# New preparation of the weights ahead of the first pair, and 28 transposes of the identity during the first transfers

## The edit

The weights at plus and minus 1 and 2 are no longer combined first and transposed afterwards. TensorE multiplies four natural taps with scaled identities (`mix`, 256 columns wide), adds them in PSUM and so has two transposed blocks at once (`mix_wave`). Only the points at plus and minus 0.5 keep combined taps, which VectorE makes alone. Plain blocks are turned by `transpose` in place of a matmul with the identity. The low parts come from VectorE (`split_wave`: PSUM less the high part) in place of the subtraction on TensorE and ScalarE's second copy. Order, waves and banks of the beginning are new. Besides, TensorE transposes the identity 28 times into a bank that nothing reads, as soon as the identity is there.

```diff
--- before.py
+++ after.py
@@ -56,10 +56,17 @@
         return 2 * a + 1
 
 
-    W16 = 4
-    FIRST = {minus(0): 0, plus(0): 8, minus(1): 12, plus(1): 16, minus(2): 20, plus(2): 24, INF: 28}
+    UNIT, W16, DOUBLE, HALVED, INF_TAPS = 0, 8, 9, 17, 28
     FROM_CONV, FROM_NMP, FROM_X = range(3)
-    GATE = {FROM_X: 5, FROM_NMP: 32, FROM_CONV: 35}
+    GATE = {FROM_X: 25, FROM_NMP: 32, FROM_CONV: 35}
+
+    def point_block(v, g):
+        if g == 4:
+            return W16
+        if v == INF:
+            return INF_TAPS + g
+        return (UNIT, DOUBLE, HALVED)[v // 2] + 2 * g + (1 if v % 2 == 0 else 0)
+
     GATE_R, GATE_Z, GATE_N = range(3)
     BLOCKS = 38
...
@@ -151,8 +157,8 @@
         adjT = [sb(f"adjT{k}", [P, BP, 512]) for k in range(2)]
         hidden = sb("hidden", [P, 2, T])
 
-        u_nat = [tile[:, k, :].rearrange("o (i g) -> o i g", g=4) for tile in (hidden, expd, amask) for k in range(2)]
-        tap_parts = [[tile[:, k, :].rearrange("o (i g) -> o i g", g=4) for k in range(2)] for tile in adjT]
+        u_nat = [amask[:, k, :].rearrange("o (i g) -> o i g", g=4) for k in range(2)]
+        tap_even, tap_odd = (adjT[1][:, k, :].rearrange("o (i g) -> o i g", g=4) for k in range(2))
         xc_hi = sb("xc_hi", [P, T], F32R)
...
@@ -164,9 +170,6 @@
         n_t = sb("n_t", [P, T])
         d = sb("d", [P, T])
         yT = sb("yT", [P, T])
-
-        quarter2, quarter3, half_even, half_odd, odd_halved = (
-            tile[:].rearrange("o (i g) -> o i g", g=4) for tile in (r_t, z_t, d, n_t, u))
         st = sb("st", [P, 2 * TILES, 6])
         mean = sb("mean", [P, 2 * TILES])
         half = sb("half", [P, 2 * TILES])
@@ -176,6 +179,10 @@
         shift = sb("shift", [P, 2 * TILES])
         neg_mean = sb("neg_mean", [P, 2 * TILES])
         x1 = sb("x1", [P, TILES, D])
+
+        mix_x1 = x1[:].rearrange("c t f -> c (t f)")
+        mix = ((yT[:, P:3 * P], yT[:, 0:2 * P], yT[:, P:3 * P], yT[:, 0:2 * P]),
+               (yT[:, P:3 * P], u[:, 0:2 * P], mix_x1[:, 0:2 * P], mix_x1[:, 2 * P:4 * P]))
         h_hi = sb("h_hi", [P, T], F32R)
         h_lo = sb("h_lo", [P, T], F32R)
...
@@ -345,8 +348,9 @@
         TAIL_LN2 = [PAIRS + BP + 1 + k for k in range(BP)]
 
 
-        WAVES = [(CV, 0, 4), (GNH, 4, 4), (GR, 8, 4), (GZ, 12, 4), (GR, 16, 4), (GZ, 20, 4), (GR, 24, 4),
-                 (A1, 28, 4), (GR, 32, 3), (A1, 35, 3)]
+        WAVES = [(DA, UNIT, 4), (CV, W16, 1), (DB, UNIT + 4, 4), (A1, DOUBLE, 4), (GZ, DOUBLE + 4, 4),
+                 (GZ, HALVED, 4), (GR, HALVED + 4, 4), (GZ, GATE[FROM_X], 3), (GR, INF_TAPS, 4),
+                 (A1, GATE[FROM_NMP], 3), (GR, GATE[FROM_CONV], 3)]
         assert sum(n for _, _, n in WAVES) == BLOCKS
 
...
@@ -450,11 +452,6 @@
 
             pool.wait_ge(bn_var, 1)
             pool.tensor_tensor(bn_r[:], bn_t[:], minus_half[:, 0:2], ALU.pow).then_inc(bn_rsqrt, 1)
-
-            taps = conv2_nat[:, :, 0:16].rearrange("o i (g b) -> o i g b", b=4)
-            pool.wait_ge(quarters, 1)
-            pool.tensor_tensor(half_odd, taps[:, :, :, 1], quarter3, ALU.add).then_inc(half_terms, 1)
-            pool.tensor_tensor(half_even, taps[:, :, :, 0], quarter2, ALU.add).then_inc(half_terms, 1)
             pool.wait_ge(bn_ready, 1)
...
@@ -505,10 +502,6 @@
 
             pool.wait_ge(rows_loaded, 16 * 4)
             build_lr(0)
-            pool.wait_ge(half_terms, 2)
-            pool.wait_ge(half_scaled, 1)
-            pool.tensor_tensor(u_nat[minus(2)], half_even, odd_halved, ALU.subtract).then_inc(half_ready, 1)
-            pool.tensor_tensor(u_nat[plus(2)], half_even, odd_halved, ALU.add).then_inc(half_ready, 1)
             pool.wait_ge(gin_loaded, 16 * 2)
             pool.tensor_copy(gin1_hi[:], gin1[:]).then_inc(gin_hi_ready, 1)
             pool.wait_ge(gin_hi_ready, 1)
...
@@ -680,54 +673,36 @@
                 act.activation(w_hi[:, first:first + blocks, :], ps[:, bank, 0:blocks * P], ACT.Copy)\
                     .then_inc(w_hi_ready, 1)
 
-            def copy_rest(n):
-                bank, first, blocks = WAVES[n]
-                act.wait_ge(w_rest, n + 1)
-                act.activation(w_lo[:, first:first + blocks, :], ps[:, bank, 0:blocks * P], ACT.Copy)\
-                    .then_inc(w_split, 1)
-
-            taps = conv2_nat[:, :, 0:16].rearrange("o i (g b) -> o i g b", b=4)
-            act.wait_ge(conv2_loaded, 16)
-            act.activation(quarter3, taps[:, :, :, 3], ACT.Copy, scale=0.25)
-            act.activation(quarter2, taps[:, :, :, 2], ACT.Copy, scale=0.25).then_inc(quarters, 1)
             act.wait_ge(conv1_turned, 1)
             act.activation(conv1_hi[:], ps[:, GZ, 0:P], ACT.Copy).then_inc(conv1_hi_ready, 1)
             copy_x(0)
             act.wait_ge(vecs_turned, 1)
             act.activation(cols[:], ps[:, CV, 0:VECS], ACT.Copy).then_inc(cols_ready, 1)
+            copy_wave(0)
             copy_x(1)
             act.wait_ge(bn_ready, 1)
             act.wait_ge(pads_ready, 1)
             first_conv_out(0)
-            copy_wave(0)
-            act.wait_ge(half_terms, 1)
-            act.activation(odd_halved, half_odd, ACT.Copy, scale=0.5).then_inc(half_scaled, 1)
-            first_conv_out(1)
+            copy_wave(1)
             act.wait_ge(msgse_turned, 1)
             act.activation(msgse[:, 0:P + 3], ps[:, GZ, 0:P + 3], ACT.Copy).then_inc(msgse_ready, 1)
-            copy_wave(1)
-            copy_rest(0)
+            first_conv_out(1)
             copy_wave(2)
             v_first(0, 0)
...
@@ -821,21 +791,11 @@
                 dve.tensor_tensor(x_lo[k % RING][:], ps[:, turn_bank(k), :], x_hi[k % RING][:].bitcast(F32),
                                   ALU.subtract).then_inc(x_ready, 1)
 
-            def weight_parts(a):
-
-                alpha = ALPHAS[a]
-                taps = conv2_nat[:, :, 0:16].rearrange("o i (g b) -> o i g b", b=4)
-                dve.scalar_tensor_tensor(tap_parts[a][0], taps[:, :, :, 2], alpha ** 2, taps[:, :, :, 0],
-                                         ALU.mult, ALU.add)
-                dve.scalar_tensor_tensor(tap_parts[a][1], taps[:, :, :, 3], alpha ** 2, taps[:, :, :, 1],
-                                         ALU.mult, ALU.add).then_inc(tap_terms, 1)
-
-            def weights_at(v):
-                a = v // 2
-                even, odd = tap_parts[a]
-                dve.wait_ge(tap_terms, a + 1)
-                dve.scalar_tensor_tensor(u_nat[v], odd, ALPHAS[a] if v == plus(a) else -ALPHAS[a], even,
-                                         ALU.mult, ALU.add).then_inc(u_ready, 1)
+            def split_wave(n):
+                bank, first, blocks = WAVES[n]
+                dve.wait_ge(w_hi_ready, n + 1)
+                dve.tensor_tensor(w_lo[:, first:first + blocks, :], ps[:, bank, 0:blocks * P],
+                                  w_hi[:, first:first + blocks, :].bitcast(F32), ALU.subtract).then_inc(w_split, 1)
 
             def padded(tile, at, n=2):
                 return tile[:, at:at + 4 * VN].rearrange("c (j s) -> c j s", s=4)[:, :, 0:n]
...
@@ -1017,17 +977,30 @@
                                   x1b[:, ts], ALU.add).then_inc(y2_ready, 1)
 
 
+            dve.wait_ge(ident_ready, 1)
+            for at, c in ((0, -1.0), (P, 1.0), (2 * P, 1.0)):
+                ins = dve.tensor_scalar(yT[:, at:at + P], ident[:], c, None, ALU.mult)
+            ins.then_inc(mix_ready, 1)
+            for tile, at, c in ((u, 0, -2.0), (u, P, 2.0)):
+                dve.tensor_scalar(tile[:, at:at + P], ident[:], c, None, ALU.mult)
+            for at, c in ((0, 4.0), (P, 4.0), (2 * P, -8.0), (3 * P, 8.0)):
+                ins = dve.tensor_scalar(mix_x1[:, at:at + P], ident[:], c, None, ALU.mult)
+            ins.then_inc(mix_ready, 1)
+
+
+            taps = conv2_nat[:, :, 0:16].rearrange("o i (g b) -> o i g b", b=4)
             dve.wait_ge(conv2_loaded, 16)
-            weight_parts(0)
+            dve.scalar_tensor_tensor(tap_even, taps[:, :, :, 2], 0.25, taps[:, :, :, 0], ALU.mult, ALU.add)
+            dve.scalar_tensor_tensor(tap_odd, taps[:, :, :, 3], 0.25, taps[:, :, :, 1],
+                                     ALU.mult, ALU.add).then_inc(tap_terms, 1)
             dve.wait_ge(conv1_hi_ready, 1)
             dve.tensor_tensor(conv1_lo[:], ps[:, GZ, 0:P], conv1_hi[:].bitcast(F32), ALU.subtract)\
                 .then_inc(conv1_split, 1)
-            weights_at(minus(0))
             split_x(0)
             dve.wait_ge(cols_ready, 1)
             bn = cols[:, 0:8].rearrange("c (n k) -> c n k", n=2)
             dve.tensor_scalar(bn_t[:], bn[:, :, 0], BN_EPS, None, ALU.add).then_inc(bn_var, 1)
-            weights_at(plus(0))
+            split_wave(0)
             dve.wait_ge(bn_rsqrt, 1)
             dve.tensor_tensor(bn_scale[:], bn[:, :, 1], bn_r[:], ALU.mult).then_inc(bn_scaled, 1)
             dve.wait_ge(bn_scaled, 1)
...
@@ -1216,32 +1203,35 @@
                 bank, first, blocks = WAVES[n]
                 for k in range(blocks):
```

(207 more changed lines are left out.)

14 lines of the change are left out of this document (removed).

## The program it belongs to

```python
xc = transpose(x, (0, 2, 1))
h = relu(bn(conv1d(xc, conv1_w, 0)))
h = bn(conv1d(h, conv2_w, 8))                      # 17 taps
x_conv = transpose(relu(h + xc), (0, 2, 1))
s = x @ w_se.T + b_se                               # 3 columns
A = exp(-squared_distances(s))
x_nmp = A @ relu(x @ w_msg.T + b_msg)
gi = concat([x_conv, x_nmp]) @ w_ih.T + b_ih        # gates r, z, n
gh = x @ w_hh.T + b_hh
r = sigmoid(gi_r + gh_r); z = sigmoid(gi_z + gh_z); n = tanh(gi_n + r * gh_n)
x1 = layernorm(x + (1 - z) * n + z * x)
h = (1 + eps) * x1 + adj @ x1
out = layernorm(x1 + relu(h @ W1 + b1) @ W2 + b2)
```

## Baseline

| what | value |
|---|---|
| time, median of 3 runs | 475.4 us (473.82 to 477.21) |
| the profiled execution's own time | 477.46 us |
| its span | 475.7 us |
| mean granted TensorE clock | 0.966 |
| TensorE (PE) busy | 424.1 us, 89% |
| VectorE (DVE) busy | 336.4 us, 71% |
| ScalarE (ACT) busy | 274.1 us, 58% |
| GpSimd (POOL) busy | 129.6 us, 27% |
| start of the first matmul | 7.12 us |

### One profiled run, no edit

One profiled execution on the slowest core, in us unless ns is written; L12 is line 12 of the kernel. 1 busy time (PEld: TensorE's weight loads), 2 busy tenths in 40 slices (PEclk: granted clock), 3 DMA queues, 4 the chain that ended last, 5 costly groups with the idle time before them and its releaser, 6 DMA issues.

```text
span 475.7 us, 7291 instructions
## 1 busy us (share of the span) xinstructions
PE 424.1 (89%) x2512; PEld 371.6 (78%) x2512; DVE 336.4 (71%) x722; ACT 274.1 (58%) x517; POOL 129.6 (27%) x318
## 2 busy tenths in 40 slices
PE   3788688999999999999999999999999998997872
PEld 2678677988888979797979788888889797975652
DVE  3854357679786888689776976797868876865434
ACT  4534345657566566666675657575665655544523
POOL 5532001314141405050323314141415050512022
PEclk9989799999999999999999999999999999997978
DMA  8500100202020102010020202010101010000001
GB/s 214 195 2 1 50 19 1 66 1 66 23 67 24 68 22 68 22 64 27 23 68 22 68 1 79 11 45 23 44 23 45 22 47 22 2 22 1 22 1 44
DMA packets 14921, 19.47 MB, mean 41 GB/s; under 512 B 1011, under 2 KB 10630, under 8 KB 14758
## 3 DMA queue, kind: packets, MB, share of 16 engines
q1 hardware_dynamic: 14590, 17.77, 11.3%
q10 hardware_dynamic: 168, 1.12, 0.7%
q0 software_dynamic: 128, 0.13, 0.5%
HBM read 14.82 MB, written 4.19 MB: 40 GB/s over the span
## 4 chain that ended last, share of the span: by engine, by line
PE 56%; DVE 23%; ACT 10%; issue 5%; POOL 4%; DMA 1%; DVEq 0%; POOLq 0%; ACTq 0%
PE ps L1158 10%; PE ps L1159 9%; PE ps L1160 9%; PE ps L1368 6%; POOL d L526 3%; PE ps L1425 3%; PE ps L1230 2%; PE ps L1335 2%; DVE v_t L879 2%; PE ps L1324 2%; DVE yc L912 2%; PE ps L1385 2%; PE ps L1415 2%; DVE amask L948 2%; ACT expd L590 2%
## 5 line engine op out<-in xcount | busy, mean ns | idle before, releaser
L1158 PE MATMUL ps<-v_hi,w_hi 128*128 128x256 f32 x272 | 83.2, 306 | 15.9 <-DVE v_lo L884 12.3
L526 POOL TENSOR_TENSOR d<-xT,n_t 128x512 f32<-128x512 f32 x15 | 22.9, 1526 | 232.9 <-ACT n_t L643 232.9
L1159 PE MATMUL ps<-v_lo,w_hi 128*128 128x256 f32 x272 | 79.4, 292 | 0.0
L1160 PE MATMUL ps<-v_hi,w_lo 128*128 128x256 f32 x272 | 79.0, 291 | 0.0
L1158 PEld LDWEIGHTS ps<-v_hi,w_hi 128*128 128x128 f32 x272 | 53.1, 195 | 23.0 <-DVE v_lo L884 14.0
L1159 PEld LDWEIGHTS ps<-v_lo,w_hi 128*128 128x128 f32 x272 | 53.3, 196 | 0.4
L1160 PEld LDWEIGHTS ps<-v_hi,w_lo 128*128 128x128 f32 x272 | 53.4, 196 | 0.0
L912 DVE SCALAR_TENSOR_TENSOR yc<-m_pm,ls,yc 128x512 f32<-128x512 f32 x48 | 34.8, 765 | 0.0
L1425 PE MATMUL ps<-gin,hidden 128*128 128x128 f32 x256 | 33.1, 285 | 0.9 <-ACT hidden L664 0.8
L1425 PEld LDWEIGHTS ps<-gin,hidden 128*128 128x128 f32 x256 | 31.5, 200 | 1.9 <-ACT hidden L664 1.8
L1368 PE MATMUL ps<-adjT,x 128*128 128x256 f32 x128 | 30.3, 380 | 1.0 <-DVE late L1016 1.0
(11 more groups left out here) (183 smaller groups left out, 1138.4 us busy)
## 6 DMA issues: line engine op xcount, KB each, us to landing
adj_nat<-in_adj_dram SPq DMA_DIRECT2D x16, 512.0 KB, 3.2
x_nat<-in_x_dram SPq DMA_DIRECT2D x16, 256.0 KB, 2.6
out_dram<-late SPq DMA_DIRECT2D x15, 256.0 KB, 2.2
late<-in_L_gnn_conv_w_dram ACTq DMA_DIRECT2D x1, 1088.0 KB, 5.4
ih_nat<-in_L_gnn_w_ih_dram SPq DMA_DIRECT2D x1, 384.0 KB, 10.1
gin<-in_L_gnn_W_dram SPq DMA_DIRECT2D x2, 128.0 KB, 8.0
out_dram<-late SPq DMA_DIRECT2D x2, 128.0 KB, 1.7
hh_nat<-in_L_gnn_w_hh_dram SPq DMA_DIRECT2D x1, 192.0 KB, 9.0
```

The lines of the kernel that those rows point to most:

```text
L526: pool.tensor_tensor(d[:], xT[i % T_RING][:], n_t[:], ALU.subtract).then_inc(d_ready, 1)
L1158: pe.matmul(dst, w_hi[:, block_, :], moving_hi, start=start, stop=False)
L1159: pe.matmul(dst, w_hi[:, block_, :], moving_lo, start=False, stop=False)
L1160: return pe.matmul(dst, w_lo[:, block_, :], moving_hi, start=False, stop=stop)
```

## On the chip

The kernel now needs 4.6% less time.

The changed kernel took 453.61 us (median of 4 runs, 450.66 to 454.43) beside 474.61 us for the kernel before. The ratio is 0.9544, with a 95% interval of 0.9477 to 0.9612: about 21 us are gone, twice what was forecast.

The account below looks back on a forecast made before the run. The prediction took the steady loop to be bound by TensorE. Gates about 12 us earlier, less 2 us for unseen waits, gave 475.4 - 10 = 465.4, stated as 466.0 us, range 459 to 473.

Parts of the forecast that it names:

- the loop behind is bound by TensorE and keeps the gain: Steady loop after the beginning: limited by TensorE, it passes on the beginning's 10 us and adds no gain of its own.
- 12 us earlier less 2 us for unseen waits: Before the steady loop: first pair's gates about 12 us earlier in the new order, 2 us given back for waits.
- TensorE's own work hardly changes: Weight preparation: 64 mix passes add 16 us; removed waves, halved passes and subtractions save 8, about 4 and 4 us.
- the warmed start: Start of the kernel: the 28 transposes warm TensorE, so the first mix runs faster, saving up to 3 us.
- a loss of 2 us in one stretch: Before the steady loop: after a wait TensorE runs at granted clock 0.62 for 5 us, losing about 2 us.
- The price of the mixes: Weight preparation: 32 fp32 products of 256 columns, 64 passes at 0.25 us, cost 16 us in all.
- The danger named for the other side: Mixes: strided loads not hidden, a pass costs 0.25 + 0.24 us, 15 us more, about 481 us; slower had chance 0.06.
- The waits were the thing to remove: Before the steady loop: 14.5 us of waits between TensorE, ScalarE and VectorE; mixes let TensorE run from 9 to 28 us.
- The 28 transposes of the identity: Start of the kernel: they need 4.2 to 7.4 us, taken as 6, and end near 7.5 us as the transfer lands.

## Review

### Why the direction was right and the size was not

The forecast was 466 us, a gain of some 10 us, in a range of 459 to 473 us; the kernel took 453.6 us. The main cause of the gain is the new beginning, in which the first turn of the loop ends 16.7 us of span earlier: with the new beginning but the old order in the loop the kernel took 459.5 us, beside 475.5 us before. A change of order inside the steady loop brings the other 6.7 us of span. The forecast missed the second altogether and took too little for the first.

**The step that failed first: "the loop behind is bound by TensorE and keeps the gain".** The forecast treated the change as one of the weight preparation and put the loop's share at nothing. But the change also reorders the loop itself, in lines that the cut diff does not print: ScalarE's copy of the aggregate goes ahead of four normalizations that took 1.65 us together, and in the even turns the split of the infinite point goes forward on ScalarE and VectorE. With only the old order put back from the second turn on, the changed kernel took 459.5 us in place of 453.6; with only the new order put in, the kernel before took 470.9 us beside 475.5. An odd turn is 0.87 us shorter and an even one 0.18 us. TensorE was 96% busy in the steady loop before (48.05 of 50 us), and this share hid that nearly all of the last 4% were two waits in every pair of turns, of 0.63 and 1.18 us. With the copy of the aggregate alone made late again the odd turns were back at 24.32 us and the kernel at 457.2 us, so this swap carries most of it.

**The size of the first turn: forecast 12 us earlier less 2 us for unseen waits, measured 16.7.** The waits were sized about right. From the first matmul on real data to the second turn the kernel before was idle on TensorE for 12.9 us (69.6 less 56.7 busy), the changed one for 3.6 us (52.7 less 49.0): 9.3 us less. Waits of up to 1.0 us remained in the changed kernel, so there was something to hold back for. What the forecast had too small is the busy time, which fell by the other 7.7 us. "TensorE's own work hardly changes" failed by 2.6 us: its busy time on the weights went from 21.3 to 18.7 us. The rest, about 5 us, are the same matmuls in less time. In the first microseconds two rows of transposes of x and the first convolution took 3.6 us before and 2.0 us now, behind the 28 transposes; the forecast had the warmed start in its 12 us, as "up to 3". And the slow clock behind waits, told as a loss of 2 us in one stretch, was no term of the sum. The kernel before had three slow stretches ahead of its second turn, with granted clocks of 0.66, 0.62 and 0.70 over 5 us each. With its two longest waits filled by transposes that nobody reads, they stood at 1.00, and the second turn began 3.3 us earlier. In the changed kernel the column reads 1.00 up to 65 us; the longest wait ahead of its second turn is 1.0 us.

The Trainium skill, "TensorE: Matmul & The Clock Gate", section "Part 1: The HAM clock gate", states two clocks, 1.2 GHz for an array that was idle and 2.4 GHz for a busy one. The traces agree: four equal transposes took 1.06 us at the start and 0.60 us later, and filling the waits was enough to remove the slow stretches.

**The price of the mixes: right.** The forecast said that 64 passes of mixes at 0.25 us, 16 us, would replace about as much. The mixes kept TensorE busy for 15.15 us, 0.237 us a pass, so the strided weight load is hidden behind the 256 columns. The other 22 blocks took 3.5 us. Part of the 2.6 us saved comes from turning blocks by `transpose`: four took 0.65 us, where four blocks as matmuls with the identity had taken 2.02 us. The danger named for the other side, a pass of 0.49 us and 481 us in all, didn't come.

**The waits were the thing to remove: right.** The point product that had waited 3.59 us for a split now follows its predecessor without a gap. The low parts come from VectorE, which had the room: it was busy for 71.6 in place of 56.6 of the first 100 us.

**The 28 transposes of the identity: right where they act, hardly to be seen in the whole.** Forecast were 6 us for them, an end near 7.5 us, and up to 3 us gained. They took 6.03 us and ended at 7.55 us. Without them the first mix took 6.44 us in place of 3.94 and the second turn began 2.4 us later; but the kernel took 454.6 us beside 453.6, a difference that four runs each don't resolve. In the kernel before, whose beginning waits for other engines, the same transposes made no difference that the runs resolve (ratio 1.0, 0.9954 to 1.0046): the second convolution began at 15.39 us with them and at 15.37 us without.

What stays open is how the gain of the beginning divides between the mixes, the move of the low parts to VectorE and the new order there. None of the three was taken back alone: only their sum, the clock's part and the transposes' part were measured.

### What to carry to other kernels

Read a diff to its end for lines that run in every turn: one swap of two lines, 0.87 us in an odd turn, came to 5.0 us of the span. A copy that TensorE waits for belongs ahead of work that it doesn't wait for. A removed wait on TensorE pays twice where the granted clock falls behind it, so slow stretches belong into the sum with the waits ahead of them. Dummy matmuls ahead of the real work helped only where TensorE's own work was the next limit: the second turn began 2.4 us earlier ahead of a chain of mixes, and 0.6 us earlier, with no gain in the time, where a wait for another engine came next. Inside long waits, ahead of many matmuls, they gave 3.3 us.

### What the runs showed of the hardware

- The column of the granted clock doesn't show the slow start. Without the 28 transposes it reads 1.00 from 5 to 15 us, though 16 passes took 6.44 us in place of 3.94. Early on, the durations of equal matmuls say more.
- A weight load that picks every 17th element costs a pass of 256 columns hardly anything: 64 such passes kept TensorE busy for 0.237 us each, eight with plain weights for 1.89 us, 0.236 each. With matmuls of 128 columns a stride shows: eight passes over blocks with every 4th element took 2.02 us, 0.25 a pass, against 0.14 for plain ones (six passes in 0.83 us). Turned by `transpose`, four blocks with every 4th element took 0.65 us, about as long as four plain ones (0.60 us).
- Behind a wait of about 1.7 us at the second turn's start the clock fell to 0.66 in one profiled execution and not in another of almost the same kernel; the turn took 26.48 and 24.97 us. Repeated runs of one kernel differ along with their mean granted clock: among those of the kernel before with the 28 transposes are one of 472.39 us at 0.976 and one of 479.25 us at 0.958. That is more than many changes are worth.
